# Attention scores from four 32-row groups of on-chip queries and keys, in four passes, and feed-forward tiles of four batches by 32 queries

## What was changed

The weight columns are put in another order on load, so that the 32 rows of each key head stand in partitions 32g to 32g+31. Queries stay in SBUF as `qh` and `ql` (high and low), keys in `k_all`; `q_scratch`, `qs` and `ks` are gone. The ALiBi rows, the mask and the maxima have tiles of their own, `aq` and `ak`, with 5 or 7 rows in each of the four 32-row groups. A score tile is the sum of four matmuls (three products and the `aq`/`ak` one), each on one row group. Scores and transposed scores are made in rounds of two uses, a use being two key heads in one double bank; the uses go round three double banks (`wide[0]` to `wide[2]`). Values and sums are separate groups between the rounds. A feed-forward tile takes 32 queries of four batches, the last one 4 queries of all 16; loads of `x` and stores of the output are split into four. The hardware loops are written out, quantising starts with the down weights, and the sums of the weights' absolute values use two buffers in place of four.

```diff
+ROUNDS = ((("s", 0, 0, 0), ("s", 0, 0, 1)),
+          (("s", 0, 1, 0), ("t", 2, 1, 1)),
+          (("s", 0, 1, 1), ("t", 2, 1, 0)),
+          (("s", 0, 2, 0), ("t", 2, 2, 1)),
+          (("s", 0, 2, 1), ("t", 2, 2, 0)),
+          (("s", 0, 3, 0), ("t", 1, 0, 1)),
+          (("s", 0, 3, 1), ("t", 1, 0, 0)))
+def _tables():
+    uses = [(("s", b, head, half), half) for b, head in SCORES_AT.values() for half in range(2)]
+    turn = [("t", 0, 0, 0), ("t", 0, 0, 1)]
+    turn += [(kind, b - behind, i, half) for b in range(2, B) for r in ROUNDS for kind, behind, i, half in r]
+    uses += [(use, (n + 2) % 3) for n, use in enumerate(turn)]
...
-                for k in range(2):
-                    g, h = divmod(2 * u + k, HPG)
-                    mm = nc.tensor.matmul(wide[u % 2][0:SQ, k, 0:SKP], qs[b % SLOTS][0:ROWS_S, g, h * SQ:(h + 1) * SQ],
-                                          ks[b % SLOTS][0:ROWS_S, g, :], start=True, stop=True)
-                mm.then_inc(s_done, 1)
...
+            def claim(use):
+                ahead = AHEAD[use]
+                if ahead is None and PAIR[use] == 2:
+                    pe.wait_ge(kl_ready, B)
+                elif ahead is not None and ahead[0] == "s":
+                    pe.wait_ge(s_maxed, NUMBER[ahead])
+                elif ahead is not None:
+                    pe.wait_ge(exp_done, 2 * NUMBER[ahead])
...
+            def scores_pass(b, head, half, n, g):
+                r, out = slice(32 * g, 32 * g + 32), wide[PAIR["s", b, head, half]][0:SQ, g % 2, 0:SKP]
+                if n < 3:
+                    q, k = ((qh, 0), (ql, 0), (qh, 1))[n]
+                    return nc.tensor.matmul(out, q[r, b, head, :], k_all[r, b, k, :], start=(n == 0), stop=False, tile_position=(32 * g, 0))
+                r = slice(32 * g, 32 * g + ROWS_S)
+                return nc.tensor.matmul(out, aq[b % AQ_SLOTS][r, head * SQ:(head + 1) * SQ], ak[b % AK_SLOTS][r, :],
+                                        start=False, stop=True, tile_position=(32 * g, 0))
...
+            def round_of(first, second):
...
+                    claim((kind, b, i, half))
+                for n in range(4):
+                    for kind, b, i, half in (first, second):
+                        for g in (2 * half, 2 * half + 1):
+                            mm = (scores_pass if kind == "s" else scores_t_pass)(b, i, half, n, g)
+                        if n == 3:
+                            mm.then_inc(s_done if kind == "s" else st_done, 1)
...
+            def attention_step(b):
...
+                round_at(0)
+                if b >= 3:
+                    sums(b - 3, 2)
+                turn_maxima(b - 1)
+                round_at(1)
+                values(b - 2, 0)
+                round_at(2)
+                sums(b - 2, 0)
+                round_at(3)
+                values(b - 2, 1)
+                round_at(4)
+                sums(b - 2, 1)
+                round_at(5)
+                values(b - 2, 2)
+                round_at(6)
```

The loads, the stores and the tiles of the feed-forward part:

```diff
-            for s in range(B // XG):
-                store_q(s)
...
-                if 2 <= b < B - 2:
-                    sp.wait_ge(st_done, (b - 1) * UNITS)
-                    load_qk(b + 2)
...
+    def tokens(a, t):
+        if t < NT:
+            return a[t // 3 * 4:t // 3 * 4 + 4, t % 3 * 32:t % 3 * 32 + 32, :]
+        return a[:, 96:SQ, :].rearrange("b q d -> q b d")
...
+                for r, i in part_rows(t, rows):
+                    sp.dma_start(tokens(out, t)[i], ob[par][r, :]).then_inc(out_stored[par], 16)
...
-            for t in range(3):
-                step(t, t % 2, t // 2)
-            pairs_loop(eng, 3, 6, step)
-            for t, rows in ((9, (P, P, P)), (10, (P, P, TAIL)), (11, (P, P, 0))):
-                step(t, t % 2, t // 2, *rows)
+            for t in range(NT):
+                step(t, t % 2, t // 2, P, P, 0 if t == NT - 1 else TAIL if t == NT - 2 else P)
```

More of the change, by code:

```diff
@@ L54 @@
 UNITS = len(KT_AT) * G
-PAIRS = H // 2
-ROWS_S = 3 * DH + 5
-ROWS = ROWS_S + 2
+T_USES = UNITS // 2
+S_USES = H // 2
+ROWS_S = 5
+ROWS_T = 7
+NM_STORES = 2 * HPG
+AQ_SLOTS, AK_SLOTS = 3, 4
 XG = 4
@@ L65 @@
 LN_EPS, Q_EPS, RMS_EPS = 1e-5, 1e-5, 1e-6
-ABS_EARLY = 5
 ABS_AT = {2: 5, 4: 6, 6: 7, 8: 8, 10: 9, 12: 10, 14: 11}
[L69 to L72, removed]
+SCORES_AT = {8 + i: divmod(i, HPG) for i in range(8)}
 STORED_K = 2 * SKP * 4
 QUANT_BYTES = QCH * 2
[L77 to L86, removed]
+QUANT_ORDER = [*range(2 * QN // 3, QN), *range(2 * QN // 3)]
+ROUNDS = ((("s", 0, 0, 0), ("s", 0, 0, 1)),
[6 rows of a table added]
+LAST_T = ((14, 1), (14, 2), (15, 0), (15, 1), (15, 2))
+def _tables():
[3 more added lines that the diff above has]
+    uses += [(use, (n + 2) % 3) for n, use in enumerate(turn)]
+    uses += [(("t", b, kt, half), 1 + half) for b, kt in LAST_T for half in range(2)]
+    pair, number, ahead, held, count = {}, {}, {}, {}, {"s": 0, "t": 0}
+    for use, p in uses:
+        count[use[0]] += 1
+        pair[use], number[use], ahead[use] = p, count[use[0]], held.get(p)
+        held[p] = use
+    last = {p: [u for u, q in uses if q == p and u[0] == "t"][-1] for p in range(3)}
+    return pair, number, ahead, last
+PAIR, NUMBER, AHEAD, LAST_ON = _tables()
 def flamingo_block(nc, x, ctx_t, mask, gates, wq, wk, wv, wo, w_ffn, ln_w, alibi_q, alibi_k, eye, out):
@@ L121, in flamingo_block @@
     r_w = place[0]
-    w_q = new("w_q", [P, WCH, F], BF16)
+    k_all = new("k_all", [P, B, 2, SKP], F32R)
+    r_k2 = r_w + size([P, 2 * C, F], BF16)
+    end_w = place[0]
+    w_gu = at(r_w, "w_gu", [P, 2 * C, F], BF16)
     r_o = place[0]
-    o_t = new("o_t", [P, HPG, T], F32)
+    qh = new("qh", [P, B, HPG, SQ], F32R)
+    o_t = at(r_o, "o_t", [P, B, HPG, SQ], F32)
+    r_l = place[0]
+    ql = new("ql", [P, B, HPG, SQ], F32R)
     r_v = place[0]
@@ L138, in flamingo_block @@
     r_i = place[0]
[L139 to L144, removed]
+    abs_bufs = [new(f"abs{i}", [P, F], F32) for i in range(2)]
+    aq = [new(f"aq{i}", [P, HQ], F32R) for i in range(AQ_SLOTS)]
@@ L145, in flamingo_block @@
+    ak = [new(f"ak{i}", [P, SKP], F32R) for i in range(AK_SLOTS)]
     r_p = place[0]
     p_t = new("p_t", [KT, UNITS, HQ], F32)
-    (cth1, ctl1), e = over(r_p, ("cth1", [P, CTW], F32R), ("ctl1", [P, CTW], F32R))
+    end_p = place[0]
+    (cth1, ctl1), r_wv = over(r_p, ("cth1", [P, CTW], F32R), ("ctl1", [P, CTW], F32R))
+    (wv_f, wk_f, wk_h), e = over(r_wv, ("wv_f", [P, C, P], F32), ("wk_f", [P, C, P], F32), ("wk_h", [P, C, P], F32R))
+    assert e <= end_p
+    wv_l = at(r_wv, "wv_l", [P, C, P], F32R)
@@ L148, in flamingo_block @@
     cth, ctl = [cth0, cth1], [ctl0, ctl1]
-    end_a = place[0]
-    (wq_f, wq_h, wq_l, xh1, abs_a0, abs_a1), e = over(
+    (wq_f, wq_h, wq_l, xh1, aq_f, ak_f, mask_u, mask_r), e = over(
         r_w, ("wq_f", [P, C, D], F32), ("wq_h", [P, C, D], F32R), ("wq_l", [P, C, D], F32R),
[L153 to L157, removed]
@@ L158, in flamingo_block @@
-    assert e <= r_v
-    abs_b = [over(r_o + i * size([P, XG, 2, HQ], F32R), (f"abs_b{i}", [P, F], F32))[0][0] for i in range(2)]
-    abs_bufs = [abs_a0, abs_a1, *abs_b]
+        ("xh1", [P, C, HQ], F32R), ("aq_f", [P, HQ], F32), ("ak_f", [P, SKP], F32),
+        ("mask_u", [B, SK], U8), ("mask_r", [B, SK], F32R))
+    assert e <= end_w
     (xl0, xl1, xt0), e = over(r_v, ("xl0", [P, C, HQ], F32R), ("xl1", [P, C, HQ], F32R), ("xt0", [SQ, XG, D], F32))
     assert e <= r_c
-    (xh0, xt1), r_x = over(r_p, ("xh0", [P, C, HQ], F32R), ("xt1", [SQ, XG, D], F32))
@@ L164, in flamingo_block @@
-    assert r_x <= end_a
+    (xh0,), e = over(r_l + 3 * size([P, XG, HPG, SQ], F32R), ("xh0", [P, C, HQ], F32R))
+    assert e <= r_v
+    (xt1,), e = over(r_xt, ("xt1", [SQ, XG, D], F32))
+    assert e <= r_i
     xh, xl = [xh0, xh1], [xl0, xl1]
@@ L177, in flamingo_block @@
     assert e <= end_all
[L178 to L187, removed]
+    (w_dn, wo_f, wo_h), e = over(r_c, ("w_dn", [P, C, F], BF16), ("wo_f", [P, HPG, D], F32), ("wo_h", [P, HPG, D], F32R))
     assert e <= r_i
-    (oh, ol), e = over(r_wo, ("oh", [P, HPG, P], F32R), ("ol", [P, HPG, P], F32R))
+    wo_l = at(r_c + size([P, C, F], BF16), "wo_l", [P, HPG, D], F32R)
+    quant_in, e = over(r_i, *((f"quant_in{i}", [P, QCH], F32) for i in range(2)))
+    (oh, ol), e = over(e, ("oh", [P, HPG, P], F32R), ("ol", [P, HPG, P], F32R))
+    assert e <= r_i + 2 * size([P, F], F32)
     (lnw,), e = over(r_i, ("lnw", [P, F], F32))
-    assert e <= r_a
     (xb0, xb1, x1_0, x1_1, xd, xq_f, xq0, xq1, x_int, act0, act1, ident_b), e = over(
@@ L272, in flamingo_block @@
         q_done, qh_ready, ql_ready = sem("q_done"), sem("qh_ready"), sem("ql_ready")
-        q_stored = [sem(f"q_stored{i}") for i in range(2)]
-        abs_loaded = [sem(f"abs_loaded{i}") for i in range(4)]
+        abs_loaded = [sem(f"abs_loaded{i}") for i in range(2)]
         abs_done = sem("abs_done")
@@ L287, in flamingo_block @@
```

(212 more changed lines are left out.)

450 lines of the change are left out of this document (195 added, 255 removed).

## The program it belongs to

```
Q = (layernorm(x) @ Wq) / sqrt(32);  K = ctx @ Wk;  V = ctx @ Wv        # per batch
scores = Q K^T + slope[h] * (key - query);  masked keys -> lowest float
x = x + tanh(g_xattn) * (softmax(scores) @ V) @ Wo
y = quant8(layernorm(x));  h = silu(y @ wq(w_gate)) * (y @ wq(w_up))
x = x + tanh(g_ffn) * quant8(rms_norm(h, ln_weight)) @ wq(w_down)
```

## The kernel as it stood

| what | before |
|---|---|
| median of 3 runs | 521.67 us |
| the profiled execution | 518.26 us, span in the profile 516.5 us |
| TensorE (PE) busy | 462.7 us, 90% |
| VectorE (DVE) busy | 365.9 us, 71% |
| ScalarE (ACT) busy | 326.5 us, 63% |
| GpSimd (POOL) busy | 231.4 us, 45% |
| granted TensorE clock, mean | 0.98 |
| chain that ended last, by engine | PE 47%, ACT 17%, DVE 16%, DMA 10%, issue 7% |
| DMA | 85.49 MB in 62833 packets |

### Its profile

How to read it: one execution, slowest core, us unless ns; L and a number is a source line. 1 busy time by engine, 2 the same in 40 slices (tenths; PEclk the granted TensorE clock), 3 DMA queues, 4 the chain that set the end, 5 groups by cost and what they waited for, 6 DMA issues and landing times.

```text
span 516.5 us, 8017 instructions
## 1 busy us (share of the span) xinstructions
PE 462.7 (90%) x2696; PEld 295.8 (57%) x2710; DVE 365.9 (71%) x675; ACT 326.5 (63%) x577; POOL 231.4 (45%) x250
## 2 busy tenths in 40 slices
PE   1399997999989999997999988988999999999956
PEld 1399987889975455554555554434454545555522
DVE  4598563447766888887888875377777777777762
ACT  0357636676655656666656666577777777777760
POOL 1010000000128776864373692057767777777630
PEclk9999997999998999999989999999999999999988
DMA  7779978999957988999668812014533333333323
GB/s 182 171 240 386 370 256 331 238 353 303 253 139 172 200 203 226 216 216 218 134 140 175 199 59 104 0 32 92 114 92 78 89 88 91 86 89 91 73 51 72
DMA packets 62833, 85.49 MB, mean 166 GB/s; under 512 B 37362, under 2 KB 48834, under 8 KB 61006
## 3 DMA queue, kind: packets, MB, share of 16 engines
q1 hardware_dynamic: 57614, 59.87, 46.5%
q0 software_dynamic: 3456, 12.58, 8.5%
q10 hardware_dynamic: 1728, 12.58, 6.9%
HBM read 57.94 MB, written 9.85 MB: 131 GB/s over the span
## 4 chain that ended last, share of the span: by engine, by line
PE 47%; ACT 17%; DVE 16%; DMA 10%; issue 7%; SPq 2%; POOL 0%; ACTq 0%; POOLq 0%; DVEq 0%
PE bank L1300 12%; PE wide L1474 6%; PE bank L1395 5%; PE wide L1369 5%; PE bank L1383 5%; PE bank L1398 4%; DMA qs<-nm_t 4%; PE wide L1300 4%; PE bank L1484 3%; ACT p_t L736 3%; DMA wq_f<-wq 2%; ACT sq_junk L858 2%; ACT act L848 2%; DVE small L1157 2%; DMA ct<-ctx_t 2%
## 5 line engine op out<-in xcount | busy, mean ns | idle before, releaser
L1034 DVE TENSOR_REDUCE row_max<-wide 100x2 f32<-100x722 f32 x128 | 110.1, 903 | 25.4 <-PE wide L1369 24.0
L736 ACT ACTIVATE p_t<-bank 121x400 f32<-121x400 f32 x192 | 91.4, 506 | 54.5 <-PE bank L1383 51.1
L1474 PE MATMUL wide<-w_q,xq 128*128 128x512 bf16 x372 | 85.5, 380 | 3.9 <-DVE h L1151 2.9
L582 POOL TENSOR_TENSOR z<-h,lnw 128x512 f32<-128x512 f32 x48 | 61.0, 1273 | 15.3 <-DVE h L1151 14.7
L1474 PEld LDWEIGHTS wide<-w_q,xq 128*128 128x128 bf16 x384 | 35.5, 98 | 51.9 <-DVE h L1151 8.1
L1383 PE MATMUL bank<-qs,ks 103*121 103x400 f32 x144 | 52.1, 391 | 8.4 <-ACT p_t L736 6.1
L536 POOL DMA_DIRECT2D quant_in<-w_ffn x24 | 14.3, 595 | 99.0 <-PE bank L1348 92.5
L866 ACT ACTIVATE z<-z,small 128x1024 f32<-128x1024 f32 x24 | 29.6, 1235 | 29.4 <-DVE small L1185 29.4
L1383 PEld LDWEIGHTS bank<-qs,ks 103*121 103x121 f32 x144 | 25.4, 183 | 39.7 <-ACT p_t L736 16.1
L1484 PE MATMUL bank<-w_q,yq 128*128 128x512 bf16 x190 | 45.5, 393 | 2.2 <-DMA yq<-y_int 1.7
L979 DVE TENSOR_TENSOR ctl<-ct,cth 128x1445 fp32r<-128x1445 f32 x16 | 26.6, 1664 | 26.5 <-ACT cth L641 26.5
(11 more groups left out here) (169 smaller groups left out, 990.7 us busy)
## 6 DMA issues: line engine op xcount, KB each, us to landing
quant_in<-w_ffn POOLq DMA_DIRECT2D x24, 512.0 KB, 6.1
ct<-ctx_t SPq DMA_DIRECT2D x16, 722.0 KB, 8.9
abs_b<-w_ffn ACTq DMA_DIRECT2D x7, 1024.0 KB, 7.6
ks<-k_all SPq DMA_DIRECT2D x36, 181.0 KB
q_scratch<-qhl SPq DMA_DIRECT2D x16, 400.0 KB, 6.9
abs_a<-w_ffn ACTq DMA_DIRECT2D x5, 1024.0 KB, 7.1
qs<-q_scratch SPq DMA_DIRECT2D x12, 400.0 KB
xb<-x SPq DMA_DIRECT2D x12, 256.0 KB, 2.9
```

Of the source, the lines that this page charges most:

```text
L582: nc.gpsimd.tensor_tensor(z[par][0:rows, c], h[0:rows, c], lnw[0:rows, c], ALU.mult).then_inc(z_done, 1)
L736: nc.scalar.activation(p_t[:, j, :], bank[j % 2][0:KT, 0:HQ], ACT.Exp).then_inc(exp_done, 1)
L1034: nc.vector.tensor_reduce(row_max[b % 2][:, 2 * u:2 * u + 2], wide[u % 2][0:SQ, :, 0:SK], AX_X, ALU.max).then_inc(s_maxed, 1)
L1474: mm = nc.tensor.matmul(wide[j % 2][0:rows, m, :], xq[par][:, c, 0:rows], w_q[:, m * C + c, 512 * j:512 * j + 512], start=(c == 0), stop=( ...
```

## A guess before measuring

The prediction took TensorE to bound the kernel: 521.67 us, plus 48 for longer attention steps over 14 batches, minus 8 for loads, transfers and unrolled loops, about 561 us. It predicted 560 us, range 522 to 608.

## On the chip

The edit cost 25.6% of the run time.

The changed kernel takes 651.38 us, the median of 4 runs (648.62 to 654.03); beside it the kernel before took 520.65 us. The ratio is 1.2555, 95% interval 1.2422 to 1.2689: 131 us slower, and outside the range of the prediction.

A forecast was written before the change was run, and what follows sets the result against it.

The forecast's parts named there:

- Bound by TensorE: Attention steps of batches 2 to 15: TensorE's matmuls set the pace, 11.3 us a step before the change.
- no gain from the removed transfers: Queries' and keys' trip through memory: removing it was said to help little, as it lies mostly off the path.
- A pass of four small matmuls: Score matmuls cut into four by rows: 0.25 us likeliest for four, 0.17 side by side, 0.33 to 0.40 if loads queue.
- The fear that weight loads of four row groups queue up: Score matmuls: loads one after another, each occupying an estimated 0.08 to 0.10 us, make four cost 0.33 to 0.40 us.
- Every round waits for the maximum of the round before: Attention rounds: three PSUM pairs, two claimed per round, so a round takes four passes plus 1.1 us; 14.7 us a batch likeliest.
- Which VectorE must have reduced: 0.90 us.: Wait between attention rounds: VectorE's reduction of the pair the previous round filled first was put at 0.90 us.
- The clock.: TensorE in the attention steps: the prediction names no clock change and gives it no term in the time.
- 8 us back from earlier loads and unrolled loops: Outside the attention steps: earlier loads, fewer transfers and unrolled feed-forward loops may give back an estimated 8 us.
- The sum: Whole kernel: 521.67 + 48 - 8, given as about 561 us.

## Review

### Why the prediction was wrong

The main cause of the outcome is a wait across three engines that the new order of work makes once in each attention step, and what it does to TensorE's clock. VectorE normalises an earlier batch ahead of a row maximum, and waits for an inverse that ScalarE makes only behind the exponentials of the same round (a round is the four passes of small matmuls that fill two PSUM bank pairs; seven make a step). In the stretch read closely TensorE is idle for 2.35 us, and its granted clock goes to half, from 2.4 to 1.2 GHz. With the inverse moved ahead of the last exponentials, one line, the kernel takes 575.7 us and not 651.4: 76 of the 131 us by which the changed kernel is slower.

- **Bound by TensorE, and no gain from the removed transfers.** Right for the kernel before, in which TensorE was busy for 94% of the attention (159.5 of 170 us) and waited there 2.1 us for transfers, none of them of queries or keys. With the change the DMA share in the attention fell from 0.74 to 0.15, and the steps still got longer. After the change the steps are bound by waits between the engines.
- **A pass of four small matmuls was put at 0.25 us, 0.17 if perfectly parallel.** Mis-sized: passes start 0.17 us apart at full clock, 0.31 us at half. The fear that weight loads of four row groups queue up did not come true, so the 0.08 to 0.10 us that the prediction set for each load does not show in the time. The Trainium skill, in "TensorEngine Tiling (Array Packing)", section "Tiling Modes", says that different tiles can load weights and multiply in parallel; the 0.17 us agree.
- **Every round waits for the maximum of the round before, and takes four passes plus 1.1 us.** The mechanism was right, the size small: at the measured pass this gives 1.78 us, the trace has 2.00 us at full clock, 14.0 us for seven rounds, with a group of values or sums inside each but one, as forecast. With the reduction cut from 361 keys to 64, on top of the inverse moved, the kernel went on from 575.7 to 534.4 us, so this wait is worth about 41 us with what it does to the clock.
- **"Which VectorE must have reduced: 0.90 us."** This is the step that failed. The sum let the reduction start as soon as its scores were there. In VectorE's order a normalising operation stands ahead of it, and in ScalarE's order the inverse that this one needs stands behind two exponentials. These operations are the old ones; their changed places make 3.1 us out of 0.9, once in each of 13 steps.
- **The clock.** The sum took all durations at the full clock of the kernel before, without saying so. Its mean over the attention steps was 0.68, where before it was 0.98; this is the second term that failed, as it was put at nothing without a reason. With needless matmuls put where TensorE had stood idle, and the order of VectorE and ScalarE as it was, the clock rose to 0.88 and the kernel fell from 651.4 to 613.2 us, so 38 us or more are the price of the clock alone. The 76 us fit with that: the thirteen idle stretches add up to 26.8 us, which leaves an estimated 49 us to the clock. The Trainium skill says in "TensorE: Matmul & The Clock Gate", section "What's actually happening", that the throttled state is the default and that activity releases it. The filled wait agrees with it.
- **8 us back from earlier loads and unrolled loops.** Not there. Behind the last step the changed kernel takes 6.1 us more than the one before (209.7 against 203.6), and 3.1 more with the inverse moved (206.6); what makes them is not shown. Before the first step it took 2.2 us more (156.6 against 154.4), but that is within its scatter: two kernels with the same code up to there, that with the inverse moved and that with the idle stretch filled, took 153.4 and 151.9 us.
- **The sum.** 521.67 + 48 - 8 is 561.7 and not 561; nothing hangs on it.

With the inverse moved, the forecast of 560 us is 16 us short of the 575.7 us measured. That it comes so near is in part luck: a pass was taken too long, the rest of the round and the clock too lightly. From the kernel before (523.1 us in the runs beside these) to the changed one the measured pieces are: 11 us that are left with the inverse moved and the maxima short (534.4 us), 41 us for the wait for each maximum, and 76 us for the wait behind the inverse, the clock counted in each. The 11 us were not tried alone. They are not more waiting: with both edits TensorE is idle for 5% of the attention (165.9 of 174 us busy), and in the kernel before it was for 6%. The traces point to the changes between matmuls on row groups and those on column groups, but no run shows it: a round takes 0.93 us to the next group of values or sums, of which four passes are 0.68, and six single groups now stand between the rounds of a step, where before there were three double ones.

### What to carry to other kernels

When work is cut into rounds that share a few buffers, write down for each round who frees its buffer, and follow that engine's own order back to the first thing it waits for: an old operation on which nothing waited where it stood may now stand between a round and its bank. Price a new wait of TensorE twice, once by its length and once by the clock behind it, at both of the durations that a trace shows. Four matmuls of a quarter of the height, side by side, are no faster than one of full height: the layout is worth it only if what it takes away was on the path.

### What the runs showed of the hardware

Four matmuls on 32-row groups, each with its own weights of 100 or 121 columns, start as a pass 0.17 us behind the pass before (0.25 us behind the first of a round), though they add into the same banks. One full-height matmul of the kernel before takes as long (two start 0.33 us apart). The pass that uses only 5 or 7 rows of each group starts at the same distance. At the granted clock of 0.50 the same pass takes 0.31 us and the eight records of a value group 1.56 us in place of 0.88.

How long a wait was didn't settle by itself what the clock did. In the changed kernel passes at half clock stand during or within 3 us behind each of the thirteen waits of 1.45 to 2.89 us. The kernel before has one wait of that size, 2.05 us, and its clock stays at 1.00 around it and until 256 us:

```profile
245.33 0.44 PE L1383 MATMUL bank<-qs,ks 103*121 103x400 f32 x1 [2.05 <-ACT p_t L736]
```

```profile
244.00:248.00 4.00, 2.67 (x23) 1.53 (x23) 2.06 (x4) 3.90 (x9) 0.92 (x1) 1.00 0.44 95
```

What else differs around the two is not settled by these runs. With the inverse moved, most waits of the steps are 0.2 us, one a step is 1.0 us and a single one is 1.9 us. Of the thirteen waits of 1.0 us, four (those that end at 168.8, 240.5, 269.7 and 331.4 us) have passes at half clock within about 2 us behind them, and nine do not; the mean clock was 0.92. With short maxima, where that wait is 0.4 us, it was 0.97, and 0.98 before the change.

A label of the trace was misleading. With the inverse moved, most rounds are told to wait 0.2 us for ScalarE's exponentials (`p_t`); here is the summary of the waits of TensorE from 160 to 360 us:

```profile
PE wide L1386 <- ACT p_t L729: 22.9, 65, 1.0
PE wide L1386 <- DVE row_max L1035: 4.1, 10, 1.9
```

With the reductions shortened too and the exponentials as they were, the first line is gone, and this is what is left from 160 to 320 us:

```profile
PE wide L1386 <- DVE row_max L1035: 6.6, 14, 1.6
PE wide L1386 <- DMA aq<-nm_t: 1.3, 3, 0.5
```

By the code a round waits for a maximum of the round just before it and for exponentials of the round before that one. In the changed kernel the round at 179.69 us is told to wait for ScalarE: the reduction that it needs ends at 179.54, the exponentials that it needs had ended by 177.6, and those that end at 179.63 belong to the round between. So the label names the operation that ended last, and the code and the run tell which one the round needed.
